# The skip term of a selective scan moved from ScalarE to TensorE, with three fewer half sums on GpSimd

**Trace summary.** One profiled execution on the slowest core, in us unless ns is written; L12 is line 12 of the kernel. 1 busy time (PEld: TensorE's weight loads), 2 busy tenths in 40 slices (PEclk: granted clock), 3 DMA queues, 4 the chain that ended last, 5 costly groups with the idle time before them and its releaser, 6 DMA issues. The chain is left out here.

```text
span 839.4 us, 13736 instructions
## 1 busy us (share of the span) xinstructions
PE 719.4 (86%) x4716; PEld 599.2 (71%) x4716; DVE 623.8 (74%) x683; ACT 602.4 (72%) x1611; POOL 378.7 (45%) x234
## 2 busy tenths in 40 slices
PE   5959599898997998989986678796999999986996
PEld 5949489597795996976964446684898888764553
DVE  4248799999999999999999997313344454366983
ACT  2388999999999999999999772455333332158782
POOL 0406769789789798797896983000000000000000
PEclk9969989999999999999998568998999999998998
DMA  8540200201102002002025200791110000000101
GB/s 289 173 165 2 89 1 2 100 13 44 68 0 88 22 0 89 22 12 99 0 89 182 89 1 22 230 316 73 48 49 30 19 36 38 1 1 0 34 23 33
DMA packets 18500, 54.31 MB, mean 65 GB/s; under 512 B 2449, under 2 KB 3473, under 8 KB 16914
## 3 DMA queue, kind: packets, MB, share of 16 engines
q1 hardware_dynamic: 18450, 53.72, 19.1%
HBM read 48.32 MB, written 5.39 MB: 64 GB/s over the span
## 5 line engine op out<-in xcount | busy, mean ns | idle before, releaser
L1013 POOL TENSOR_TENSOR h<-h,bc 128x896 f32<-128x896 f32 x126 | 263.5, 2091 | 105.1 <-DVE h L1417 64.9
L1131 ACT ACTIVATE dA<-dt,a_neg 128x111 f32<-128x111 f32 x1024 | 293.6, 377 | 11.6 <-DVE h L1417 11.1
L1417 DVE TENSOR_TENSOR_SCAN h<-dA,u 128x896 f32<-128x896 f32 x128 | 257.0, 2008 | 7.0 <-ACT dA L1131 7.0
L1256 PE MATMUL yb<-h,ident 128*128 128x224 f32 x640 | 156.4, 389 | 37.9 <-POOL h L1017 17.2
L1256 PEld LDWEIGHTS yb<-h,ident 128*128 128x128 f32 x640 | 125.9, 208 | 61.1 <-POOL h L1017 20.7
L1408 DVE TENSOR_TENSOR u<-u,bc 128x896 f32<-128x896 f32 x128 | 140.4, 1098 | 8.3 <-PE pre L1193 3.4
L1200 PE MATMUL pre<-hT,w_in 128*128 (+1 forms) x1024 | 121.0, 279 | 1.5 <-ACT z L1064 1.1
L1200 PEld LDWEIGHTS pre<-hT,w_in 128*128 128x128 f32 x1024 | 120.8, 196 | 1.8 <-ACT z L1064 1.3
L1017 POOL TENSOR_TENSOR h<-h 128x448 f32<-128x448 f32 x94 | 106.5, 1133 | 7.4
L1267 PE MATMUL pre<-w_out,ym 128*112 128x512 f32 x128 | 64.0, 646 | 5.2 <-ACT z L1095 5.2
L1217 PE MATMUL pre<-hid,diag 128*128 128x112 f32 x512 | 59.7, 275 | 2.5 <-ACT hid L1055 2.5
(11 more groups left out here) (169 smaller groups left out, 965.5 us busy)
## 6 DMA issues: line engine op xcount, KB each, us to landing
bc<-bc_dram SPq DMA_DIRECT2D x8, 1792.0 KB, 6.5
raw<-in_L_ffn_w_dram SPq DMA_DIRECT2D x2, 4096.0 KB, 28.6
w_in<-in_L_attn_W_in_dram SPq DMA_DIRECT2D x8, 512.0 KB, 7.9
hT<-in_ctx_dram SPq DMA_DIRECT2D x4, 750.0 KB
kv<-in_ctx_dram SPq DMA_DIRECT2D x4, 750.0 KB
w_out<-in_L_attn_W_out_dram SPq DMA_DIRECT2D x1, 2048.0 KB, 15.7
x_dram<-x SPq DMA_DIRECT2D x8, 224.0 KB, 2.3
xa<-x_dram SPq DMA_DIRECT2D x8, 224.0 KB, 7.8
```

Source lines behind the costliest of these rows:

```text
L1013: i = nc.gpsimd.tensor_tensor(states, states, of_states(bc[p], 1, k), ALU.mult)
L1131: i = nc.scalar.activation(dA[:, k % RA, (c * NU + n) * L + 1:(c * NU + n + 1) * L], dt[p][:, ct, 1:L], ACT.Exp, scale=a_neg[:, ct, state: ...
L1256: i = nc.tensor.matmul(yb[g % 2][:, 0:NC * L].rearrange("p (c t) -> p c t", c=NC), ident[:, :], h[:, k % RH, :, n, :], start=False, skip_g ...
L1417: nc.vector.tensor_tensor_scan(states, dA[:, k % RA, :], u[:, k % RU, 0:NC * NU * L], 0.0, ALU.mult, ALU.add).then_inc(scan_done, 1)
```

**Old kernel.**

| what | before |
|---|---|
| median of 3 runs | 839.84 us (838.78 to 841.50) |
| profiled execution | 841.2 us, its span 839.4 us |
| busy over the span: TensorE, VectorE, ScalarE, GpSimd | 86%, 74%, 72%, 45% |
| mixer with its loop | about 59 to 527 us of the span |
| VectorE scans (L1417) | 128 x 2,008 ns |
| VectorE inputs u (L1408) | 128 x 1,098 ns |
| GpSimd products with C (L1013) | 126 x 2,091 ns |
| GpSimd half sums (L1017) | 94 x 1,133 ns |
| ScalarE skip terms (L1119) | 64, the first at 76.1 us, the last at 511.0 us |

**Task.**

```python
conv_out = silu(causal_depthwise_conv(hidden, conv_w, conv_b))
dt_in, Bm, Cm = split(conv_out @ W_x, [128, 144])
delta = softplus(dt_in @ W_dt + b_dt)
for t in range(L):                       # lax.scan, per batch
    h = exp(delta[t][:, None] * A) * h + (delta[t] * conv_out[t])[:, None] * Bm[t]
    y[t] = sum_n(h[:, n] * Cm[t, n])
y = y + conv_out * d_param               # the skip term
y = y * silu(gate)
x = x + (y @ W_out + b_out)
```

**Modification.** The skip term `conv * d_param` is no longer written to PSUM by ScalarE ahead of each group. A fifth diagonal (of `d_param`) is built beside those of the convolution taps, and TensorE opens each sum with two matmuls of that diagonal with `conv`. The semaphores that ordered ScalarE's writes, and the two matmuls at the start that opened the PSUM regions, are gone. The list of halved units loses 1, 5 and 8, so that in these units GpSimd only multiplies, and TensorE sums four states.

```diff
-    halved=(0, 1, 2, 3, 4, 5, 6, 7, 8, 11, 13, 15),
+    halved=(0, 2, 3, 4, 6, 7, 11, 13, 15),
...
-            diag = sb("diag", [P, TAPS, CT, P])
+            diag = sb("diag", [P, TAPS + 1, CT, P])
...
                     def silus(b, p):
                         act.wait_ge(mix_ready, 2 * b + 2)
-                        due(act, skip_ready, GROUPS * (b - 1))
+                        due(act, nsum_done, UNITS * (b - 1))
...
-                    def skip_term(b, p, g):
-
-                        due(act, y_ready, GROUPS * b + g - 1)
-                        for c in range(NC):
-                            ct = NC * g + c
-                            i = nc.scalar.activation(yb[g % 2][:, c * L:(c + 1) * L], conv[p][:, ct, :], ACT.Identity,
-                                                     scale=vec[:, ct, DP:DP + 1])
-                        i.then_inc(skip_ready, 1)
...
                     def period(b, p, late, this, more):
                         for s in range(UNITS):
-                            unit = unit_at(b, p, s, SUM_LAG, late, this)
-                            if unit and unit[2] % UPC == 0:
-                                skip_term(unit[0], unit[1], unit[2] // UPC)
...
-                    act.wait_ge(sums_open, 1)
                     run(act, period)
...
                     def sum_states(b, p, k):
                         g, q = k // UPC, k % UPC
                         if q == 0:
-                            pe.wait_ge(skip_ready, GROUPS * b + g + 1)
+                            due(pe, y_ready, GROUPS * b + g - 1)
+                            for c in range(NC):
+                                nc.tensor.matmul(yb[g % 2][:, c * L:(c + 1) * L], diag[:, TAPS, NC * g + c, :],
+                                                 conv[p][:, NC * g + c, :], start=(c == 0), stop=False)
...
                             i = nc.tensor.matmul(yb[g % 2][:, 0:NC * L].rearrange("p (c t) -> p c t", c=NC), ident[:, :],
-                                                 h[:, k % RH, :, n, :], start=False, skip_group_check=True,
+                                                 h[:, k % RH, :, n, :], start=False,
                                                  stop=(q == UPC - 1 and n == terms - 1))
...
-                    for i in range(2):
-                        m = nc.tensor.matmul(yb[i][:, 0:NC * L], ident[:, :], w_in[:, 0, 0:NC * L], start=True, stop=True)
-                    m.then_inc(sums_open, 1)
                     pe.wait_ge(hT_ready, B)
                     pe.wait_ge(w_out_loaded, 16)
+                    pe.wait_ge(diag_ready, TAPS + 1)
                     run(pe, period)
...
+                    nc.vector.tensor_tensor(diag[:, TAPS, :, :], ident[:, :].unsqueeze(1).broadcast_to([P, CT, P]),
+                                            vec[:, :, DP:DP + 1].broadcast_to([P, CT, P]), ALU.mult).then_inc(diag_ready, 1)
                     norm_stats(1, B - 1, 2)
```

More of the change, by code:

```diff
@@ L850, in decoder_block @@
             cleared = sem("cleared")
-            sums_open = sem("sums_open")
             bout_loaded, moved_ready, moved_stored = sem("bout_loaded"), sem("moved_ready"), sem("moved_stored")
@@ L869, in decoder_block @@
             taken_done, taken_ready = sem("taken_done"), sem("taken_ready")
-            prod_done, skip_ready, y_ready, out_psum, x1_ready = (
-                sem("prod_done"), sem("skip_ready"), sem("y_ready"), sem("out_psum"), sem("x1_ready"))
+            prod_done, y_ready, out_psum, x1_ready = (
+                sem("prod_done"), sem("y_ready"), sem("out_psum"), sem("x1_ready"))
             GROUPS = CT // NC
```

**Predicted.** The prediction took VectorE to set the pace in the loop; 1.35 us from the first batch plus 1 us from less GpSimd interference made 2.3 us, so 837.5 us, with a range of 834.3 to 842.5 us.

**Outcome.** The kernel now needs 1.1% less time.

| what | before | after |
|---|---|---|
| median | 840.67 us (4 runs, 838.78 to 841.86) | 831.25 us (4 runs, 830.85 to 831.96) |
| ratio | | 0.9891, 95% interval 0.9869 to 0.9913 |
| span of the profiled execution | 839.4 us | 830.1 us |
| from VectorE's first softplus sum `z` to the last residual of the mixer | 102.68 to 526.85, 424.17 us | 103.65 to 517.07, 413.42 us |
| from one `z` to the next in the loop | 56.49 us | 54.99 us |

The change gained 9.4 us. In 25 further executions the kernel before took 839.6 to 842.4 us 17 times, at a mean granted TensorE clock of 0.937 to 0.940, and 835.3 to 836.6 us 8 times, at 0.945 to 0.949; its four above and its profile lie near the first group, so the steps inside the loop are the finer measure of the change.

What follows compares the result with a forecast made beforehand.

Steps and rivals of the forecast that it cites:

- the suspicion that GpSimd lengthens dt x conv: VectorE's product of dt and conv in the loop: 725 ns on average against 0.39 us undisturbed, 10.7 us in the whole run.
- VectorE bounds the loop: In a 55 us stretch inside the loop VectorE is busy for 54.34 us, and no row shows it waiting for ScalarE.
- ScalarE's eight activations a batch are worth nothing in the steady loop: Removing eight ScalarE activations of 341 ns, 2.7 us a batch, gains nothing by itself, since VectorE did not wait for them.
- A gain of 1.35 us in the first batch: First batch, where VectorE waits for ScalarE: four skip terms ahead of the next batch's exponential go, 1.35 us gained once.
- The extra diagonal: At the start: the added diagonal is built while VectorE waits, and costs nothing.
- TensorE has room for 2.5 us more: Per batch in the loop: added diagonal matmuls (0.9 us) and identity matmuls (1.6 us) fit into TensorE's free 4.3 us.
- The way to slower: Added matmuls push back projections ScalarE reads; half of 2.5 us shows in seven batches, 846.3 us; chance of slower 0.14.
- GpSimd's fewer half sums give back 7 to 10% of dt x conv's delay, 1 us: Three GpSimd additions of 1.13 us a batch go, about 7% of its work; about 1 us of 10.7 us comes back.

**Why the prediction was wrong.**

The forecast was 837.5 us, 2.3 us faster; the measured time was 831.25 us, 9.4 us faster than the 840.67 us measured beside it and below the range. The direction was right, and so was the suspicion that GpSimd lengthens dt x conv. What the change gives back of it was wrong: it was priced by GpSimd's amount of work, and goes by which half sums are taken.

**The main cause.** In the loop VectorE sets the pace. Two of its instructions that read two tensors in SBUF, dt x conv and the softplus sum `z`, did not finish before a half sum of GpSimd that was running when they started: they ended 0.25 to 0.95 us after it. The change takes away the half sums of units 1, 5 and 8, and these were the ones that ran ahead of two of the four dt x conv and of `z` of each batch. Without them dt x conv fell from 732 to 456 ns on average and `z` from 1,481 to 1,067 ns, 4 x 0.276 + 0.414 = 1.5 us a batch, and the step from batch to batch fell from 56.49 to 54.99 us.

Over the mixer that adds up as follows. From the first `z` to the last residual the profiled execution became 10.75 us shorter; the dt x conv in it lost 7.5 us and the `z` 2.5 us, 10.0 together. The rest, 0.77 us, is as long as a wait of VectorE for the output projection that the kernel before has and the kernel after has not. TensorE's granted clock from 480 to 505 us was 0.67 before and 1.00 after; whether the change did that is not shown. The residual of the last batch but one, before and after:

```profile
502.17 0.69 DVE L1444 TENSOR_TENSOR x<-pre,x 112x512 f32<-112x512 f32 x1 [0.77 <-PE pre L1267]
...
492.29 0.68 DVE L1431 TENSOR_TENSOR x<-pre,x 112x512 f32<-112x512 f32 x1
```

With the list of half sums shortened alone the kernel took 830.98 us (0.991, 0.9881 to 0.9939); with the skip term moved alone 838.15 us (0.9986, 0.9956 to 1.0015). With nine half sums as after, but 1, 5 and 8 among them, it took 836.51 us and 56.28 us a batch; with eleven, none of them in such a place, 826.07 us and 54.67 us a batch, while GpSimd was as busy as before. So the places count, not the amount.

The Trainium skill says in "SBUF — State Buffer", under "Who interferes with whom", that a VectorE instruction with two SBUF inputs contends with a GpSimd instruction that reads SBUF, and under "Summary: rules for kernel authors" that the second of them to issue is blocked until the first has finished. The trace agrees: a dt x conv started at 260.87 us, the half sum ahead of it ended at 261.59, and dt x conv at 261.84.

**VectorE bounds the loop: right.** It was busy for 54.34 of 55 us before and after.

**ScalarE's eight activations a batch are worth nothing in the steady loop: right for the change made alone.** Skip term moved alone: 56.55 us a batch against 56.49. Once the collisions were gone they would have cost something: with ScalarE still writing the skip terms a batch took 55.35 us, without them 54.99. Over the six steps between the seven `z` (one in each batch but the last) that is 2.7 us (332.11 against 329.37 us), but behind the last `z` the kernel with the skip terms on ScalarE was 1.4 us shorter (82.67 against 84.05 us), for a reason that is not shown. The total times, 830.98 and 831.25 us, show no gain from moving the skip term.

**A gain of 1.35 us in the first batch: nearly right, and hidden.** From the second scan to the first `z` VectorE took 32.82 us before (69.86 to 102.68) and 31.73 after (71.92 to 103.65), 1.09 us less. The skip term alone did this: with it moved alone the stretch took 31.74 us, with the list shortened alone 32.85. But in the profiled execution after the change the second scan came 2.06 us later. The first scan was already 0.85 us late (63.75 against 62.90). The rest came with the first projection, on which the second decay waited: from 58 to 62 us TensorE had a granted clock of 0.50, its lower level of 1.2 GHz, where the execution before had 0.82. With the skip term moved alone that stretch showed 0.97, and the second scan came at 69.32; so it is no property of the changed code. The extra diagonal was built in VectorE's idle time, as said (1.22 us at 17.5 us, with nothing behind it until 30.0).

**TensorE has room for 2.5 us more: right.** It went from 50.68 to 54.00 us busy in 55, at a clock of 1.00 in both (per batch, by an estimate from its length, from 52.1 to 54.0), and VectorE waited nowhere in the loop for it. The way to slower, added matmuls that push back what ScalarE reads, did not come (its price, 846.3 us, lay outside the stated range in any case): ScalarE's wait for the convolution was 0.3 us before and 1.7 us after from 120 to 405 us, in an engine that now had time.

**GpSimd's fewer half sums give back 7 to 10% of dt x conv's delay, 1 us: here it failed.** The prediction priced the whole delay at 10.7 us and took a share of it by GpSimd's share of work, as if the collisions came at random. In a loop with fixed lags they come at the same units in every batch, and the three half sums taken were three of the four that did the harm. Of the delay of dt x conv 0.276 of 0.34 us went, 8.8 us over its 32 instances. The sum also left out `z`, which showed the same kind of delay: six of its seven instances in the loop were 0.41 us too long, 2.5 us. Of this, 1.3 us lay in the first batch, where VectorE waited for ScalarE anyway; the term of 1 us measured 10.0 us behind it. Two timelines side by side, VectorE's and GpSimd's, would have shown this ahead of the run.

**What to carry to other kernels.**

When two engines run in a fixed pattern and one instruction is longer than its shortest instance, find what the other engine does at each instance, before pricing by averages: the delay can belong to a few places, and here removing three of its four in a batch gave 1.5 us of the 1.8. On VectorE look at instructions with both inputs in SBUF while GpSimd works; move the GpSimd work to a unit ahead of which none of them stands (826.07 us with eleven half sums placed so, against 840.59). An engine that seems full but is not waited for gave nothing back by itself here (56.55 against 56.49 us a batch), but became the next limit once the first was eased (55.35 against 54.99).

**What the runs showed of the hardware.**

- Under GpSimd's half sums VectorE's instructions with two inputs in SBUF were lengthened, and those with one input in PSUM were not. In the kernel before, the scan (`dA` in SBUF, `u` in PSUM) took 2.00 to 2.02 us and the product `u` (`u` in PSUM, `bc` in SBUF) 1.08 to 1.10 us, whether a half sum, a product or nothing of GpSimd ran meanwhile.
- The delay lasts to the end of GpSimd's instruction: dt x conv ended 0.25 us after it, and took 0.37 to 0.40 us without it.
- It goes the other way round too. With the skip term moved alone, at 87.1 us a half sum and a dt x conv started within 0.01 us of each other; dt x conv took its 0.37 us and the half sum 1.37 us, where its others took 1.12 to 1.15.

```profile
87.09 1.37 POOL L1016 TENSOR_TENSOR h<-h 128x448 f32<-128x448 f32 x1
87.10 0.37 DVE L1382 TENSOR_TENSOR u<-dt,conv 128x224 f32<-128x224 f32 x1
```

- That GpSimd's next product starts 0.07 to 0.09 us after dt x conv in the loop says nothing of the hardware, as a semaphore orders it. In the last batch, where the kernel sets no such wait, the kernel after has three products that started about 0.2 us before dt x conv ended; they took 2.14 to 2.16 us where the others took 2.07 to 2.11.
